# A decoder layer on eight cores: key and query weight blocks loaded ahead of the rotary tables, and the first split moved between engines

**Profile.** One profiled execution on the slowest core, in us unless ns is written; L12 is line 12 of the kernel. 1 busy time (PEld: TensorE's weight loads), 2 busy tenths in 40 slices (PEclk: granted clock), 3 DMA queues, 4 the chain that ended last, 5 costly groups with the idle time before them and its releaser, 6 DMA issues.

```text
span 250.7 us, 3609 instructions; the slowest of 8 cores (245.4 to 250.7 us)
## 1 busy us (share of the span) xinstructions
PE 238.5 (95%) x1200; PEld 149.5 (60%) x1200; DVE 185.1 (74%) x267; ACT 145.1 (58%) x268; POOL 141.6 (56%) x154
## 2 busy tenths in 40 slices
PE   7989999999959999999999999999999999999991
PEld 7768878745416345434888888744444444468750
DVE  2478899978446979968757158878589898767854
ACT  4456643276445879673585334298578577716623
POOL 2099997059173991648384029019598905918254
PEclk9999999999977999999999999999999999999999
DMA  6997699474670040339208659883000000000004
GB/s 156 306 323 244 158 209 212 95 173 94 183 217 3 3 166 4 102 127 343 101 10 185 143 133 203 190 190 88 3 1 3 1 5 0 0 3 1 0 1 167
DMA packets 12122, 28.50 MB, mean 114 GB/s; under 512 B 4421, under 2 KB 4679, under 8 KB 11208
## 3 DMA queue, kind: packets, MB, share of 16 engines
q1 hardware_dynamic: 12104, 28.28, 41.5%
HBM read 14.44 MB, written 1.05 MB: 62 GB/s over the span
## 4 chain that ended last, share of the span: by engine, by line
PE 79%; DMA 7%; DVE 4%; ACT 3%; issue 2%; SPq 2%; POOL 1%; POOLq 0%; ACTq 0%; DVEq 0%
PE g L1269 16%; PE g L1444 14%; PE x L1325 11%; PE o_acc L1351 10%; PE g L1305 9%; PE x L1403 7%; PE s_acc L1367 4%; DMA raw<-a_wo 4%; DMA prob<-xT 2%; PE x L1563 2%; PE x L1550 1%; DVE o_lo L1023 1%; ACT prob L750 1%; DVE acc L1018 1%; PE x L1433 1%
## 5 line engine op out<-in xcount | busy, mean ns | idle before, releaser
L961 DVE TENSOR_REDUCE neg_max<-x 128x2 f32<-128x1024 f32 x64 | 75.6, 1214 | 15.6 <-PE x L1325 15.4
L750 ACT ACTIVATE prob<-g 128x512 f32<-128x512 f32 x112 | 60.8, 595 | 25.9 <-PE g L1444 25.5
L1444 PE MATMUL g<-q_stack,k_stack 98*128 98x512 f32 x128 | 48.2, 449 | 3.0 <-ACT prob L750 2.8
L1444 PEld LDWEIGHTS g<-q_stack,k_stack 98*128 98x128 f32 x128 | 22.3, 193 | 38.5 <-ACT prob L750 24.6
L1325 PE MATMUL x<-k_stack,q_stack 96*128 96x512 f32 x128 | 39.1, 408 | 0.0
L530 POOL TENSOR_TENSOR acc<-res,prob 128x512 f32<-128x512 f32 x16 | 21.9, 1393 | 23.6 <-PE s_acc L1367 13.0
L530 POOL TENSOR_TENSOR acc<-prob 128x512 f32<-128x512 f32 x16 | 21.0, 1340 | 23.5 <-PE s_acc L1367 12.0
L1351 PE MATMUL o_acc<-prob,values 128*32 128x512 f32 x224 | 30.7, 620 | 0.0
L1325 PEld LDWEIGHTS x<-k_stack,q_stack 96*128 96x128 f32 x128 | 23.8, 193 | 6.9 <-DVE neg_max L961 1.5
L1269 PE MATMUL g<-x_hi,w_hi 128*128 128x512 f32 x48 | 19.1, 399 | 1.4 <-POOL w_lo L500 0.9
L1269 PE MATMUL g<-x_hi,w_lo 128*128 128x512 f32 x48 | 18.7, 390 | 0.0
(11 more groups left out here) (193 smaller groups left out, 448.6 us busy)
## 6 DMA issues: line engine op xcount, KB each, us to landing
k_stack<-prob SPq DMA_DIRECT2D x42, 128.0 KB, 2.3
q_stack<-o_hi SPq DMA_DIRECT2D x16, 128.0 KB, 2.4
q_stack<-acc SPq DMA_DIRECT2D x14, 128.0 KB, 2.3
prob<-xT SPq DMA_DIRECT2D x4, 256.0 KB, 6.1
prob<-a_wq SPq DMA_DIRECT2D x4, 256.0 KB, 9.4
acc<-rotary SPq DMA_DIRECT2D x2, 512.0 KB, 8.4
res<-rotary SPq DMA_DIRECT2D x2, 512.0 KB, 11.6
raw<-a_wv SPq DMA_DIRECT2D x1, 1024.0 KB, 8.4
```

The lines of the kernel that those rows point to most:

```text
L750: act.activation(p_tile(layer, n)[:, c], G[i % NG][:, :], ACT.Exp, scale=SCALE).then_inc(g_evac, 1)
L961: dve.reduce_max(neg_max[:, a % 2, col:col + 2], X[n % NX][:, :].rearrange("p (t k) -> p t k", t=2), AX.X, negate=True).then_inc(x_done, 1)
L1444: pe.matmul(g_bank(("score", layer, n, c))[:, :], k_stack[0:98, slot, P * kt:P * kt + P], q_stack[0:98, slot, :], start=True, stop=True).t ...
```

**Timings so far.**

| | us |
|---|---|
| time, median of 3 | 252.72 |
| profiled execution, its own time | 252.47 |
| span of the slowest core, 7 (cores: 245.4 to 250.7) | 250.7 |
| busy PE / DVE / ACT / POOL in that span | 238.5 / 185.1 / 145.1 / 141.6 |
| mean granted TensorE clock of core 7 (cores: 0.984 to 0.996) | 0.984 |

**Task.**

```python
# x: (8, 512, 512), 16 heads of 32; weights 512x512; all float32
q = rope(x @ Wq + bq); k = rope(x @ Wk + bk); v = x @ Wv + bv
# rope: r1 = x1*cos - x2*sin, r2 = x1*sin + x2*cos over pairs of neighbouring columns
attn = softmax(qh @ kh.T / sqrt(32)); out = (attn @ vh) @ W0 + b0
x = layernorm(x + out)
x = layernorm(x + cross_attention(x, ctx_1024))   # no rope, no biases
x = layernorm(x + ffn(x))                         # 512 -> 64 -> 64*16 -> 64 -> 512
```

**Change tried.** The blocks k1 and q1 are loaded ahead of the first rotary table. The low part of k1 is computed by VectorE instead of GpSimd, and that of q1 comes one place earlier on GpSimd. ScalarE rounds k1 before it copies out unit 0, and q1 right behind that. The small copy ahead of each shuffle on VectorE, with its own wait, is gone; from the third unit on the shuffle waits for a split two units back. In every unit the product with the low part of x comes third instead of second, and in the first unit only that product waits for the low part of x; the other two wait for the high part.

```diff
@@ loads @@
             for t in range(KT):
-                if t:
+                if t > 1:
                     load_block("k", t)
-                load_block("q", t)
+                    load_block("q", t)
+                elif t == 0:
+                    load_block("q", 0)
+                    load_block("k", 1)
+                    load_block("q", 1)
                 sp.dma_start(tables[t], d["rotary"][t]).then_inc(table_in[t], 16)
@@ GpSimd @@
             times_cos(0)
-            block_low("k", 1)
+            block_low("q", 1)
             times_cos(1)
-            block_low("q", 1)
             block_low("k", 2)
@@ ScalarE @@
             act.wait_ge(small_in, 16)
+            block_high("k", 1)
             unit(SELF, 0)
-            block_high("k", 1)
+            block_high("q", 1)
             unit(SELF, 1)
             round_unit(0)
-            block_high("q", 1)
             block_high("k", 2)
@@ VectorE @@
             def swap(i):
                 dve.wait_ge(g_evac, GI["unit", SELF, i] + 1)
-                link(dve.tensor_copy(pause[:, 1:2], pause[:, 0:1]))
+                if i >= 2:
+                    dve.wait_ge(unit_split, i - 1)
                 dve.stream_shuffle(rotor(i), work_of(SELF, i)[0], [r ^ 1 for r in range(32)]).then_inc(swapped, 1)
...
             block_low("q", 0)
+            block_low("k", 1)
             for i in range(UNITS - 1):
@@ TensorE, unit(layer, i) @@
                         if k in (1, 2):
                             warm(2)
+                        pe.wait_ge(x_hi_done, k + 1)
+                    if layer == SELF and i == 0 and n == 2:
                         pe.wait_ge(x_lo_done, k + 1)
-                    w, x = ((w_hi[slot], hi), (w_hi[slot], lo), (w_lo[slot], hi))[n]
+                    w, x = ((w_hi[slot], hi), (w_lo[slot], hi), (w_hi[slot], lo))[n]
```

**After the run.** New time over old: 0.9952, so close to no change.

The kernel after takes 251.46 us (median of all 9 executions, before 252.71 us, also of 9). The ratio is 0.9952, with a 95% interval of 0.9934 to 0.9969, which is 1.2 us less, between 0.8 and 1.7. The ratios are not the quotients of the medians beside them.

A forecast was written before the change was run, and what follows sets the result against it. The prediction took TensorE to pace the first 32 us apart from two delays. Removing them was to save 0.5 and 1.0 to 1.1 us, summed to 1.6, giving 251.1 us, range 249.5 to 252.6.

The forecast's parts named there:

- first term: TensorE in unit 0: two of the second block's three matmuls run during the 0.70 us delay for x's low part; 0.5 us.
- The predicted 1.0 to 1.1 us: TensorE's idle time before k1, gone with k1's low part on VectorE ready near 12.5, before TensorE asks at about 13.9.
- The first rotary table: Behind two more blocks it lands near 13.3 us; q1's low part is ready at 15.9, needed at 16.6: 0.7 to spare.
- the strongest way to the other side: Table lands past 15 us, GpSimd delays q1 and later blocks, TensorE stops and its lower clock cost over 1.6 us: 253.5 us.
- The small copies ahead of VectorE's shuffles: Dropping them saves VectorE about 0.2 us a unit, but off the path, since TensorE doesn't wait for VectorE there: worth nothing.
- what the head saves reaches the end: Savings in the first 32 us reach the end almost whole, since TensorE runs its last 72 matmuls there without a gap.

**Why the prediction was right, and its first term was not.**

The prediction was 251.1 us, 1.6 us less than before, with a range of 249.5 to 252.6; measured were 251.46 us and 1.2 us less (0.8 to 1.7). The range also took in a gain of almost nothing, so that the time fell into it says little for the mechanism; the traces say which of the two terms of the sum was right.

**The main cause** is the removed wait of TensorE for the low part of k1, the weight block of unit 2 (unit 1 is q0). It used to be computed by GpSimd behind the first cosine product and was ready at about 15.4 us on the slowest core, with TensorE idle for about one microsecond. Computed ahead of it, it costs TensorE nothing: from the first matmul of unit 1 to that of unit 2 it takes 2.83 us instead of 3.77. With this part of the change alone, k1 and q1 loaded and split first, the kernel took 251.68 us against 252.82, a ratio of 0.9956, and the whole change has 0.9952. With the low part put back behind the cosine product the whole gain was lost and more, as that product waited for the later table as well: 254.62 us against 252.9 in the one execution compared, with unit 2 starting at 16.1 us. The predicted 1.0 to 1.1 us was right in mechanism and size (0.94 us in the trace, 1.1 us by the ratio, 0.0044 x 252.7).

**The step that was mis-sized** is the first one, that using the low part of x last would bring 0.5 us. Alone it measured a ratio of 1.0003 (0.9967 to 1.0038), and over the whole change unit 1 starts 0.1 us earlier in the mean of the cores. Counted from the end of the last rounding of x, so that the landing of x drops out, the new order starts unit 1 earlier by 0.3 us alone and by 0.1 us in the whole change; what of that reaches the time is below what the runs resolve. The 0.5 us was read from the slowest core of one profile. The 0.70 us behind it is the duration of VectorE's split; the matmuls themselves stood for 0.47 us there. And on that core nothing else stood close behind. On three of the eight cores TensorE had no wait for it at all, because it was still busy with its own matmuls, those of the warm-up among them. Where the wait is shortened, TensorE runs into the next one, the low part of q0, which VectorE computes behind the four low parts of x: with the new order alone, 7 of 8 cores wait 0.2 to 0.8 us for it. A wait was removed, and the resource behind it, VectorE's list of splits, was left as it was. This term makes up the 0.4 us by which the sum, 1.6 us, was above the measured 1.2.

**The first rotary table**, now behind two more blocks, was forecast to land at 13.3 us and to leave the low part of q1 0.7 us to spare. It let the cosine product start at 13.7 us in the mean, but between 12.5 and 15.2, and this spread wasn't in the forecast. On one core of eight, 15.2 us was past what the margin holds, and its unit 3 started 0.8 us late. So the strongest way to the other side was real, at a fraction of its price, on the core that ended 0.3 us before the slowest. The Trainium skill (DMA: Bandwidth & Descriptors, Queues, rings and completion order) says that one copy is split over up to 16 rings, each on an engine of its own, and that completion isn't first in, first out for the engine that issues. No run here shows one load overtaking another; what the traces show is that on cores that run the same program the same load was there up to 2.7 us apart, so that its landing can't be read off the bytes queued ahead alone.

**The small copies ahead of VectorE's shuffles** were put at nothing. Alone they measured 0.9978 (0.9943 to 1.0013), which doesn't prove zero, but the way from unit 1 to the first score didn't shorten (20.30 us against 20.27). The mean of the core spans moved by 0.2 us (248.1 to 247.9) with an uncertainty of 0.1, so at most a small part of the gain is theirs.

**Moving the work to VectorE** mattered less than moving it forward. GpSimd takes 1.30 us for a block where VectorE takes 0.69, and yet with the low part of k1 as GpSimd's first operation the first score came at the same 30.61 us. The Trainium skill (GPSIMD Engine Reference, Performance versus the Vector engine) gives 1.96 times for a two-input float32 addition over 2048 elements; the trace has 1.9 for this subtraction over 512, which agrees. Whether the time is the same too stayed open: the ratio to the kernel before was 0.998 (0.9955 to 1.0004).

**Loading k1 ahead of the table** mattered on some cores. With the loads put back the kernel took 251.79 us against 252.82, 0.9967 (0.9932 to 1.0003). The distance from unit 1 to unit 2 grew by just 0.1 us in the mean, but on the core where k1 landed at 13.6 us its unit started at 15.2, as before the change. How much of the gain this load order carries can't be told within that interval. The mean of the core spans puts it at 0.6 us with an uncertainty of 0.2 (247.4 against 246.7 with the load order kept), more than the 0.1 us of the head; where the rest arises was not looked into.

**That what the head saves reaches the end** held: 1.1 us at the first score, 1.2 us in the time.

**What to carry to other kernels.**

On an engine that works in order, an operation that the bottleneck needs should stand ahead of one that waits for a large load, whichever of two engines does it; look first at the place in the list, and then at the engine's speed. Before counting a removed wait, see on every core which engine releases the next step and how close behind it comes; one core of one profile doesn't show it. And where a load is moved back, compare its landing over all cores with the margin, and not one core's or the mean.

**What the runs showed of the hardware.**

The spread between the slowest and the fastest core is some 5 us before and after. The head accounts for little of it (the first scores lie 0.5 us apart before and 1.3 after); most goes with one load and with what the clock does after it. Before the change the mean granted clock from 62 to 80 us was 0.81 on the three cores with spans of 249.8 to 250.7 us, 0.91 on the two with 249.0 and 249.3, and 1.00 on the three with 245.4 to 247.5. ScalarE rounds a block of the output weights within its attention list, and the load of 1 MB issued at about 61 us takes 6.3 to 9.0 us to land, longest on core 7 before and on core 6 after, the slowest each time. The chain of the kernel after on core 6, its slowest:

```profile
60.51 8.36 DMA raw<-a_wo
...
69.44 0.59 ACT prob L753
70.02 0.04 issue
70.07 1.28 PE g L1451 x2
71.35 1.87 PE o_acc L1358 x8
```

The same place before the change, by the timeline of TensorE, first core 7, the slowest, then core 6, the fastest:

```profile
68.16 1.07 PE L1325 MATMUL x<-k_stack,q_stack 96*128 96x512 f32 x4
72.07 1.28 PE L1444 MATMUL g<-q_stack,k_stack 98*128 98x512 f32 x2 [2.84 <-ACT prob L750]
73.28 1.94 PE L1351 MATMUL o_acc<-prob,values 128*32 128x512 f32 x8
```

```profile
67.79 1.09 PE L1325 MATMUL x<-k_stack,q_stack 96*128 96x512 f32 x4
69.00 0.99 PE L1444 MATMUL g<-q_stack,k_stack 98*128 98x512 f32 x2
69.92 1.06 PE L1351 MATMUL o_acc<-prob,values 128*32 128x512 f32 x8
```

Core 7 stood for 2.84 us, and then the same eight matmuls took 1.94 us instead of 1.06: the granted clock was 0.50 from 74 to 76 us, so it had gone from its upper level, 2.4 GHz, to the lower, 1.2. Core 6, where the load took 6.3 us, went on without a gap. The stretch from 62 to 78 us before the change, first of core 0, then of core 6 (columns as above):

```profile
62.00:78.00 16.00, 13.85 (x79) 6.16 (x71) 9.94 (x13) 10.39 (x20) 7.88 (x8) 1.00 0.58 162
```

```profile
62.00:78.00 16.00, 15.88 (x97) 6.92 (x85) 11.75 (x14) 11.98 (x24) 9.67 (x9) 1.00 0.53 162
```

Core 0 was idle for 2.15 us there, 1.92 of them in one stop, and kept its clock at 1.00, while core 7 had 0.81 in that stretch. After the change core 7 stood for just 1.23 us there and had 0.50 from 72 to 76 us. So a stop doesn't always cost the clock, and its length alone doesn't say whether it will. The Trainium skill (TensorE: Matmul & The Clock Gate, Part 1: The HAM clock gate) has TensorE fall to the lower level after it was idle; before the change cores 6 and 7 agree with it, and core 0 shows a stop that had no such price. No experiment removed this wait, so what it costs the kernel stays open. The change left it as it was: the load was issued at 61.87 us on the slowest core before and at 60.51 after, moved by 1.4 us, like all that hangs on the head.
